# Orders of work around the state-space output and the second attention of a two-layer decoder

### What does this kernel compute?

```python
# layer 0: a gated state-space scan, then an attention with latent keys
y = ssd_scan(x, dt, A, Bm, Cm, D, dt_bias, z)
y = rmsnorm(y.reshape(Bb, L, D_INNER), out_norm_w)
x = layernorm(x + hidden_states + bitlinear(y, out_proj_w))
x = layernorm(x + latent_attention(x, ctx) @ W_o)
# the weights of layer 0's feed-forward are a table of 16 values read by index
gate, up = x @ lut[gate_idx], x @ lut[up_idx]
x = layernorm(x + (silu(gate) * up) @ lut[down_idx])
# layer 1: a state-space convolution, then an attention of 16 heads over 64 keys, 4 key groups
x = layernorm(x + s4d(x))
q = rmsnorm((x @ Wq + bq) per head); k = rmsnorm((ctx @ Wk + bk) per head); v = ctx @ Wv + bv
x = layernorm(x + (softmax(q @ k.T * scale + mask) @ v) @ Wo)
x = layernorm(x + fp8_blockwise_linear(x))
```

### What was edited?

It has five parts. The load of `w_q` (2 MB, the query weights of the second attention) is issued after the matmuls of `y`, the output of the first state-space scan, have ended, besides what it waited for before. One plane step moves from ahead of the transposition of `y_q` to behind the output projection. ScalarE copies the latent attention output (`latT`) ahead of the weight chunk 5. The two `values` matmul groups move from between the state-space convolution and the key sums to between the first scores and the attended values, with both copies now on ScalarE; the first key norm stands ahead of the copy of the transposed `x`, the second behind it. In the second attention the scores of the first half of the heads are computed ahead of the last quarter of the queries, VectorE follows in the same order, and of 62 `keep_warm` matmuls from there on (4, 4, 20, 14 and 20) 10 stay.

```diff
--- before.py
+++ after.py
@@ -66,8 +66,6 @@
 assert O0[OT] == INTER
 GW = KD * INTER
 IDXW = 2 * GW + OT * D
-WARM_S4, WARM_P2 = 16, 20
-
 REP_AT = (0, 2 * KD * O0[3], 2 * GW)
 REP_W = (REP_AT[1], 2 * GW - REP_AT[1], OT * D)
 DOWN_W = 384
@@ -627,7 +625,6 @@
 
             weights(4)
             values_out((0, 1))
-            weights(1)
             pe.wait_ge(done["y_q"], 1)
             k = claim("yqT", (done["yqT"], 1))
             for c in range(KI):
@@ -658,7 +655,7 @@
                 last.then_inc(mm[name], 1)
 
 
-            weights(1)
+            weights(2)
             x_transposed(1, x_a, 0, 1)
             k = claim("qc", (done["ql"], 1))
             chunks(ps[0:QC, k, 0:P], lambda q: w_dq[:, q, :], lambda q: xT[:, q, :], KD).then_inc(mm["qc"], 1)
@@ -721,7 +718,7 @@
 
             def values(a):
 
-                k = claim(("v2", a), (done["kv2"], 3) if a else (done["v2"], 1))
+                k = claim(("v2", a), (done["v2"], a + 1))
                 chunks(ps[:, k, :], lambda q: ctxT[:, q, a * P:(a + 1) * P], lambda q: w_v[:, q, :], KD).then_inc(mm["kv2"], 1)
 
             weights(1)
@@ -779,8 +776,6 @@
                 first = CONST["shift"][0] + Q * (B - 1 - l)
                 last = mmul(ps[:, k, 0:D], consts[:, first:first + P], s4m[:, l, :], start=(l == 0), stop=(l == B - 1))
             last.then_inc(mm["s4"], 1)
-            values(0)
-            values(1)
             for a in range(2):
                 pe.wait_ge(done["kv2"], a + 1)
                 k = claim(("ksum", a), (done["k2_r"], a + 1))
@@ -841,24 +836,22 @@
             query_squares(0)
             queries(2)
             query_squares(1)
+            pe.wait_ge(done["kT"], 1)
+            scores(0)
             queries(3)
+            query_squares(2)
             pe.wait_ge(done["kT"], 2)
-            scores(0)
             scores(1)
-            keep_warm(4)
-            query_squares(2)
-            keep_warm(4)
             query_squares(3)
-            keep_warm(20)
+            values(0)
             probs_transposed("p2T", "p2", 0)
-            keep_warm(14)
+            values(1)
             pe.wait_ge(done["p2T"], 1)
-            pe.wait_ge(done["kv2"], 3)
-            pe.wait_ge(done["v2"], 1)
+            pe.wait_ge(done["v2"], 2)
             attended(0)
             pe.wait_ge(load["w_o2"], loaded["w_o2"])
             claim("o2", (done["sum"], SUMS[5]))
-            keep_warm(WARM_P2)
+            keep_warm(10)
             heads_out(range(0, 1))
             probs_transposed("p2T", "p2", 1)
             heads_out(range(1, 4))
@@ -1091,9 +1084,9 @@
                     last = fn(k2s[:, a, e * B * SK:(e + 1) * B * SK], src, ACT.Square, bias=par("bk")[:, g:g + 1])
                 last.then_inc(done["kv2"], 1)
 
-            def values_out():
-                act.wait_ge(mm["kv2"], 4)
-                copy(v2[:, 1, :], ps[:, bank[("v2", 1)], :]).then_inc(done["kv2"], 1)
+            def values_out(a):
+                act.wait_ge(mm["kv2"], 3 + a)
+                copy(v2[:, a, :], ps[:, bank[("v2", a)], :]).then_inc(done["v2"], 1)
 
             def latent_out(n):
                 act.wait_ge(mm["lat"], n + 1)
@@ -1120,13 +1113,13 @@
             vo_out(2)
             vo_out(3)
             probs_out("p0T", "p0T", 1)
-            weights_out(5)
             for a in range(2):
                 act.wait_ge(mm["lat0"], a + 1)
                 for t in range(2):
                     last = copy(latT[:, :, :].rearrange("p m (b q) -> p m b q", b=B)[:, :, 2 * a + t, :],
                                 ps[:, bank[("lat0", a)], t * 256:(t + 1) * 256].rearrange("p (m q) -> p m q", q=Q))
                 last.then_inc(done["latT"], 1)
+            weights_out(5)
             ln_rstd(2)
             weights_out(6)
             xT_out(2)
@@ -1148,18 +1141,20 @@
             keys_out(0)
             keys_out(1)
             ln_rstd(4)
-            values_out()
-            for a in range(2):
+            def key_norm(a):
                 act.wait_ge(mm["ksum"], a + 1)
                 link(fn(k2s[:, a, :], ps[:, bank[("ksum", a)], :], ACT.Ln, scale=1.0 / HD, bias=eps[:, 1:2]))
                 fn(k2s[:, a, :], k2s[:, a, :], ACT.Exp, scale=-0.5).then_inc(done["k2_r"], 1)
+
+            key_norm(0)
             xT_out(4)
+            key_norm(1)
             def query_squares(n):
                 act.wait_ge(done["qh"], n + 1)
                 o = slice(HG * n, HG * n + HG)
                 fn(sq[:, :, o, :], qh[:, :, o, :], ACT.Square).then_inc(done["sq"], 1)
 
-            for n in range(4):
+            for n in range(3):
                 query_squares(n)
 
             def attended(n, t):
@@ -1181,9 +1176,12 @@
                 fn(o, o, ACT.Exp).then_inc(done["exp2"], 1)
 
             query_norm(0)
+            query_squares(3)
             exponentials(0)
             query_norm(1)
+            values_out(0)
             probs_out("p2T", "p2T", 0)
+            values_out(1)
             exponentials(1)
             for t in range(2):
                 attended(0, t)
@@ -1569,8 +1567,6 @@
             dve.wait_ge(done["plane"], WSTEPS - SIGN_STEPS)
             e4m3_scales(1, 4)
             scaled = chain(tt(f_w.rearrange("p (o n) -> p o n", n=P), wfb, f8s[:, 2, 0:4].unsqueeze(2).to_broadcast([P, 4, P]), ALU.mult))
-            dve.wait_ge(mm["kv2"], 3)
-            v.tensor_copy(v2[:, 0, :], ps[:, bank[("v2", 0)], :]).then_inc(done["v2"], 1)
             dve.wait_ge(mm["s4"], 1)
             ln_stats(ps[:, bank["s4"], 0:D])
             ln_apply(4, x_b, ps[:, bank["s4"], 0:D])
@@ -1585,9 +1581,6 @@
                 hs = slice(HG * n, HG * n + HG)
                 tt(qh[:, :, hs, :].rearrange("p b j q -> p j b q"), ps[:, bank[("q2", n)], :].rearrange("p (j b q) -> p j b q", j=HG, b=B),
                    par("bq")[:, hs].unsqueeze(2).unsqueeze(3).to_broadcast([P, HG, B, Q]), ALU.add).then_inc(done["qh"], 1)
-
-            for n in range(4):
-                queries(n)
 
             def query_norm(n):
                 dve.wait_ge(mm["ssq"], n + 1)
@@ -1606,10 +1599,14 @@
                 link(v.tensor_reduce(smx[:, 0, groups(n)], sm[:, groups(n), :], AX.X, ALU.max))
                 tt(sm[:, groups(n), :], sm[:, groups(n), :], spread(0, n), ALU.subtract).then_inc(done["sub2"], 1)
 
+            for n in range(3):
+                queries(n)
             query_norm(0)
-            shifted(0, masked_scores(0))
+            scored = masked_scores(0)
+            queries(3)
+            shifted(0, scored)
+            normalised("exp2", "p2", (0,))
             query_norm(1)
-            normalised("exp2", "p2", (0,))
             shifted(1, masked_scores(1))
             normalised("exp2", "p2", (1,))
             residual(5, "o2", x_b)
@@ -1812,6 +1809,7 @@
             get(sp, "w_v")
             sp.wait_ge(mm["xtok"], NK)
             sp.wait_ge(mm["G"], 2)
+            sp.wait_ge(mm["y"], 1)
             get(sp, "w_q")
             sp.wait_ge(mm["WVO"], 4)
             get(sp, "w_o2")
```

### What did one profiled run look like?

How to read it: one execution, slowest core, us unless ns; L and a number is a source line. 1 busy time by engine, 2 the same in 40 slices (tenths; PEclk the granted TensorE clock), 3 DMA queues, 4 the chain that set the end, 5 groups by cost and what they waited for, 6 DMA issues and landing times.

```text
span 212.6 us, 3689 instructions; the slowest of 8 cores (206.7 to 212.6 us)
## 1 busy us (share of the span) xinstructions
PE 158.2 (74%) x1440; PEld 113.7 (53%) x1440; DVE 131.5 (62%) x274; ACT 90.0 (42%) x179; POOL 70.0 (33%) x142
## 2 busy tenths in 40 slices
PE   0011939899089999397899976889999799999610
PEld 0001324454036579383488634487586499988500
DVE  0699999995998728475447890523635723770164
ACT  2350670599988657023212143044334722154000
POOL 2459890398498700688400030000000400000000
PEclk9999985999959999759699999969999999789975
DMA  5999979300691009999400063000000000000000
GB/s 152 269 303 341 344 201 147 72 3 0 90 159 21 0 11 288 277 270 166 83 0 3 0 247 151 0 0 3 3 0 0 0 3 2 3 2 0 0 0 25
DMA packets 4961, 19.33 MB, mean 91 GB/s; under 512 B 688, under 2 KB 1264, under 8 KB 4336
## 3 DMA queue, kind: packets, MB, share of 16 engines
q1 hardware_dynamic: 3216, 14.71, 21.9%
q0 software_dynamic: 1728, 4.39, 13.4%
HBM read 23.36 MB, written 0.13 MB: 110 GB/s over the span
## 4 chain that ended last, share of the span: by engine, by line
PE 64%; DVE 16%; ACT 10%; issue 5%; DMA 3%; SPq 0%; ACTq 0%; DVEq 0%
PE ps L425 13%; PE ps L492 11%; PE ps L457 8%; ACT arena L892 5%; DVE arena L1222 5%; PE ps L834 3%; PE ps L603 3%; DMA params<-in_early 3%; PE ps L626 2%; DVE arena L1219 2%; PE ps L566 2%; PE ps L673 2%; PE ps L548 2%; PE ps L815 2%; PE ps L698 2%
## 5 line engine op out<-in xcount | busy, mean ns | idle before, releaser
L895 ACT ACTIVATE arena<-ps 128x512 f32<-128x512 f32 (+4 forms) x33 | 14.9, 526 | 26.0 <-PE ps L434 15.0
L492 PE MATMUL ps<-arena,dmat 128*32 128x384 bf16 (+2 forms) x324 | 19.4, 379 | 6.2 <-ACT w_lut L895 5.9
L892 ACT ACTIVATE arena<-arena 128x512 f32<-128x512 f32 (+3 forms) x27 | 16.7, 632 | 13.9 <-DVE arena L1219 10.4
L457 PE MATMUL ps<-arena,cdiag 128*128 128x512 f32 x32 | 16.4, 657 | 0.5 <-ACT wql L895 0.5
L492 PEld LDWEIGHTS ps<-arena,dmat 128*32 128x32 bf16 x324 | 8.2, 102 | 14.9 <-ACT w_lut L895 6.3
L892 ACT ACTIVATE arena<-rep,consts 128x1840 bf16<-128x1840 bf16 x8 | 14.2, 1818 | 0.0
L1652 POOL TENSOR_TENSOR arena<-arena 128x512 f32<-128x512 f32 x2 | 2.9, 1464 | 34.1 <-ACT arena L892 34.1
L465 PE MATMUL ps<-wst,ones 128*128 128x1 f32 x4 | 0.9, 304 | 15.7 <-ACT arena L892 15.7
L1222 DVE TENSOR_SCALAR arena<-rep,consts 128x1536 bf16<-128x1536 bf16 (+2 forms) x19 | 11.5, 643 | 0.1
L425 PE MATMUL ps<-arena 128*128 128x512 bf16 (+3 forms) x48 | 9.6, 356 | 2.4 <-issue 1.8
L1686 POOL DMA_DIRECT2D rep<-in_idx x12 | 7.0, 590 | 12.7 <-DVE U L1222 12.7
(11 more groups left out here) (272 smaller groups left out, 419.2 us busy)
## 6 DMA issues: line engine op xcount, KB each, us to landing
w_o<-in_w_o SPq DMA_DIRECT2D x2, 2048.0 KB, 14.0
arena<-in_w_q SPq DMA_DIRECT2D x1, 2048.0 KB, 16.0
rep<-in_idx POOLq DMA_DIRECT2D x4, 384.0 KB, 14.0
rep<-in_idx POOLq DMA_DIRECT2D x4, 345.0 KB, 9.3
rep<-in_idx POOLq DMA_DIRECT2D x4, 343.0 KB, 9.7
arena<-in_w_in SPq DMA_DIRECT2D x1, 1288.0 KB, 10.7
U<-in_w_uqT SPq DMA_DIRECT2D x1, 768.0 KB, 13.1
arena<-in_w_qr SPq DMA_DIRECT2D x1, 768.0 KB, 6.7
```

Source lines behind the costliest of these rows:

```text
L457: last = mmul(ps[:, k, :].rearrange("p (b t) -> p b t", b=2), cdiag[:, DIAGS.index(c), q, :], xpre[:, c, :, q:q + S], start=(q == 0), stop ...
L492: last = mmul(ps[32 * g:32 * g + 32, bank[("w", c)], 0:w], dmat[:, 1 if signs else 0, m, p, :], plane[:, g, :], start=(m == 0 and p == 0), ...
L892: return nc.scalar.activation(out_, in_, func, **kw_)
L895: return nc.scalar.activation(out_, in_, ACT.Copy)
```

### What were the times without the change?

| | |
|---|---|
| median of 3 runs | 214.98 us (214.79 to 217.06) |
| the profiled execution's own time | 214.45 us |
| its span (slowest core, core 4) | 212.6 us |
| spans of the 8 cores | 206.7 to 212.6 us |
| mean granted TensorE clock of the cores | 0.908 (core 4) to 0.936 |
| TensorE busy | 158.2 us (74%) |
| VectorE busy | 131.5 us (62%) |
| ScalarE busy | 90.0 us (42%) |
| GpSimd busy | 70.0 us (33%) |
| chain that ended last, by engine | PE 64%, DVE 16%, ACT 10%, issue 5%, DMA 3% |

### What did the forecast say?

One chain through all stages, mostly TensorE with short hops to VectorE and ScalarE, sets the end. Gains on four gaps sum to 10.6 us, thus 204.4 us; with 1.4 us taken off, 205.8 us, between 202.8 and 209.5.

### What happened to the run time?

The kernel now needs 2.9% less time.

The changed kernel takes 207.85 us (median of 4 runs, 207.65 to 209.75), against 214.88 us for the kernel before (median of 4). The ratio is 0.971, with a 95% interval of 0.967 to 0.975: the medians lie 7.0 us apart, where 9.2 us were forecast. The ratio leaves out the slowest of the four runs of the kernel before (217.06 us) and so stands for about 6 us.

A forecast was written before the change was run, and what follows sets the result against it.

The forecast's parts named there:

- The stop in the matmuls of y: Matmuls of y: instructions come late behind the 2 MB w_q load; holding it back until y is done gains 3.3 us.
- slow remainder: Rest of the matmuls of y, at a granted clock of 0.50: about 0.9 us counted as gain.
- the loads issued before it may keep part of the stop: Matmuls of y: a caveat, without a size, that loads issued ahead of w_q may leave some of the 3.3 us stop.
- The plane step ahead of y_q: Transposition of y_q: it stands behind one plane step of 0.77 us; moving that step gains about 0.8 us.
- The copies of latT: Ahead of the output projection: copies stand behind a weight chunk's copy; inputs ready 1.8 us earlier, 1.7 us gained.
- The earlier x: Behind the state-space convolution: statistics start 2.3 us earlier, one key norm (1.3 us) leaves, xT ready about 4.0 us earlier.
- 3.9 us kept: Second attention: what is kept of xT's 4.0 us, with the values' 3.60 us of TensorE in gaps between scores and probabilities.
- the first scores 0.5 us earlier: Second attention: the first scores were to come 0.5 us earlier.
- The second exponentials: Second attention: the second half's exponentials wait a little for the second copy of values; no size given.
- The 1.4 us taken off for stalls and clocks: Whole kernel: 1.4 us off the gain for stalls that return with the moved load and for changed clocks.

The follow-up runs named there:

- the copies of latT alone: The kernel before with one part of the change alone, ScalarE copying latT ahead of the weight chunk 5: 214.61 us, ratio 0.995 (0.989 to 1.001).
- the second attention alone: The changed kernel with the load of w_q, the plane step and the copy of latT put back: 214.88 us, ratio 0.992 to the kernel before.

### Why was the prediction right in its direction and range, and where its steps failed?

**The main cause.** The transposed input of the second attention is ready 4.4 us earlier, because the two matmul groups of the values no longer stand between the state-space convolution and it, nor VectorE's copy of them and ScalarE's second key norm. Of this the second attention gives back 1.8 us, so 2.6 us are left: with the other parts of the change put back, the stretch from the feed-forward's sum to the end of the last layer norm took 51.2 us instead of 53.8 us. Beside it stand the copies of latT (-1.8 us in their stages), the moved plane step (-1.2 us) and the held-back load of w_q (-0.8 us). These make 6.5 us, the sum of the medians of the stages, beside the 7.0 us between the medians of the time. The agreement is closer than the evidence: in the profiled executions, of which the changed kernel's was the slowest of its four, the median core gained 4.9 us, mainly because low clocks behind the convolution took 1.6 to 3.4 us back on five of eight cores. The parts were found in the stages of the traces; the times of the copies of latT alone and of the second attention alone (ratios 0.995 and 0.992) have intervals that reach 1.00.

**The stop in the matmuls of y: the step that failed.** The prediction put the stop down to the 2 MB load of w_q and counted 4.2 us for its end with the slow remainder; 0.8 us came. Its mechanism was half right. TensorE's instructions do come late behind the loads, but w_q is not the load that matters most. With w_q held back the stop went from 2.40 to 1.98 us in the median, and the stage became 0.8 us shorter. With w_qr2, w_k and w_v (1.8 MB, issued 2.9 to 4.2 us ahead of y) held back too, the stop was gone on all cores, the stage took 5.9 us and the kernel 205.98 us. Whether holding back these three alone would do, with w_q early, was not tried. The DMA share was 0.96 to 1.04 in the window ahead of the stop, with w_q and without it: the queue was full already. The prediction's warning that "the loads issued before it may keep part of the stop" was the larger part. That the stop is a wait for instructions is shown on 56 cores of seven kernels: each stops behind the same 162nd matmul and goes on 0.9 to 1.6 us behind the end of one packet of 16 KB of instructions, which starts 3.5 to 5.8 us behind the first matmul. With the loads held back it started at 1.3 to 1.7 us, and no core stopped. The Trainium skill's page "Runtime: NRT & Kernel Launch" says under "Instruction fetch mechanics" that a sequencer refills its instructions in blocks of 16 KiB through a DMA queue of its own, and calls the cost "mostly hidden". The trace agrees on the size, and differs on the cost: beside a full queue the packet came too late for 1.7 to 3.5 us of TensorE in the kernel before.

**The plane step ahead of y_q: near the forecast size, for another reason.** Forecast were 0.8 us, from an earlier transposition of y_q, as TensorE reached it late behind a plane step of 0.77 us. That was so on three of the eight cores only (1.0, 0.5 and 0.3 us late, the most on core 4, whose rows the prediction read); on the others TensorE was there in time. With the step moved TensorE waits 0.5 to 1.5 us for y_q on every core, and on the four cores with a wait of 1.5 us the projection behind it ran at a low clock (0.50 over 3 us on cores 3 and 5). So the step from y_q to the projection's sum went from 1.83 to 2.00 us in the median. The gain is behind it, and that it came near the forecast is luck. With one plane step behind the projection TensorE waited 1.57 us for x_a, and on five of the eight cores a slow stretch followed; with two steps the wait was at most 1.05 us, and the stage lost at most 0.3 us on any core. Core 0, with a granted clock of 0.74 before, and after of 0.61 under y_q's projection and then of 0.97 to 1.00:

```profile
101.50:108.00 6.50, 5.93 (x47) 3.97 (x48) 2.13 (x4) 1.94 (x7) 3.21 (x11) 0.74 0.38 69
```

```profile
95.00:99.00 4.00, 3.31 (x32) 1.24 (x29) 1.85 (x5) 2.07 (x5) 3.45 (x16) 0.61 0.97 241
99.00:104.00 5.00, 4.78 (x52) 3.17 (x49) 2.07 (x4) 1.99 (x7) 4.12 (x16) 0.97 0.98 229
104.00:109.00 5.00, 5.00 (x52) 4.39 (x51) 3.02 (x5) 0.00 (x0) 0.39 (x2) 1.00 0.32 53
```

The median of the stage from x_a to the rotated queries is 5.3 us in all four kernels that have the moved step and issue w_k and w_v as before, and 6.6 to 6.9 us in all three that have not; it is over 6 us on none of the 32 cores with the step and on 18 of the 24 without. No run moved the step alone, but the changed kernel with w_q issued early (5.30 us) has nothing ahead of this stage that the runs with latT alone (6.85 us) and with the second attention alone (6.88 us) had not, but this step. That the longer wait makes the clock fall is likely but not shown, as six of the 24 cores had the wait and no fall.

**The copies of latT.** Forecast 1.7 us, measured 1.87 us in the stage, with the kernel that has this part alone showing the same 3.15 us.

**The earlier x, and what the attention gives back.** Forecast were 4.0 us for xT and 3.9 us kept. Measured are 4.4 us and 2.6 us. The forecast left out VectorE's conversion of the last weight matrix. Before, it began 2.1 us ahead of the end of xT's copy and was done 1.7 us ahead of the first queries, though its last piece ran beside GpSimd's product of the keys. Now that xT comes 4.4 us earlier, the conversion and the products stand side by side ahead of the first queries, which come 4.39 us behind xT instead of 2.90 us. With GpSimd's products cut to 16 of 512 columns it was 2.90 us again. The Trainium skill's page "SBUF — State Buffer" says under "Who interferes with whom" that a VectorE instruction in a mode that uses two ports contends with GpSimd for one shared pair of ports, and that the later one "fully blocks"; it names `tensor_scalar` among those that can. The rows agree in that a conversion of 0.42 us took 1.31 us beside a product of 1.34 us. At the first scores this is worth 1.5 us, where the forecast had the first scores 0.5 us earlier.

The rest of the 1.8 us is small as long as the clock holds. With the old order of the scores, the values between the probabilities and the warming matmuls taken out, full-clock stretches give 17.8 us from the first shifted scores to the sum behind the attention, where it was 17.2 us before: 0.6 us. The new order of the scores wins 0.3 us. 1.5, 0.6 and -0.3 us are the 1.8 us given back. The second exponentials do wait for the copy of the second values, as the prediction said, and by as little as it said: shifted scores to probabilities take 2.44 us instead of 2.34 us on five cores. With the order put back the kernel took 209.44 us, and there at least 1.4 us more are lost to a low clock on every core.

**The clock.** The 1.4 us taken off for stalls and clocks were needed, but as a lump whose parts were not foreseen. In the kernel before the stretch from the feed-forward's sum to the end of the last layer norm is 53.7 to 54.1 us on all cores. In the changed kernel it is 51.2 us on three, 52.8 us on three, and 54.5 us on the two that end last. On these two, the first values' matmuls ran 3.76 us, on core 3 1.96 us. Of the three with 52.8 us, core 2 had them at 3.61 us, and cores 3 and 4 a group of queries at 3.25 and 3.54 us instead of 2.03 us. The windows of core 1 and then of core 3:

```profile
174.00:178.00 4.00, 4.00 (x15) 2.54 (x14) 2.90 (x6) 0.86 (x3) 0.00 (x0) 0.59 0.01 2
178.00:182.00 4.00, 4.00 (x10) 1.97 (x8) 1.52 (x3) 1.20 (x2) 0.00 (x0) 0.56 0.00 0
```

```profile
174.00:178.00 4.00, 3.27 (x12) 1.46 (x11) 2.92 (x6) 2.32 (x6) 0.00 (x0) 1.00 0.01 2
```

A clock of 0.59 and 0.56 means the lower of the two levels, 1.2 GHz, for most of these windows. The second exponentials of the two last cores wait 3.4 us more for the values' copy.

The clock had fallen at this place before the change too, 14 to 18 us behind xT on five of the eight cores. There it met warming matmuls and cost 0.4 us at most. The 20 of core 4 took 2.29 us, on core 3, with no fall, 1.28 us:

```profile
184.00:186.00 2.00, 2.00 (x21) 2.00 (x22) 1.79 (x5) 0.42 (x2) 0.00 (x0) 0.50 0.03 8
```

```profile
183.97 2.29 PE L626 MATMUL ps<-identb 128*128 128x128 bf16 x20
```

In their place now stand the values, whose copies the second exponentials and the attended values wait for, so the same fall costs 1.6 to 3.4 us. What makes the clock fall there is open: with the values in this place it fell on two to five of the eight cores of five kernels, and on none of the kernel with GpSimd's products cut to 16 columns, which has no more warming matmuls than the changed one. The fall on the queries of cores 3 and 4, 6 to 10 us behind xT, is another. TensorE had waited 1.3 us for the first squares just ahead of it, as on all 40 cores of the five kernels that have this wait; nine of these 40 cores had such a fall on their queries, and none of the 24 cores without the wait. That the wait makes it fall is likely but not shown.

### What carries over to other kernels?

When an engine stops with nothing that it is seen to wait for while the DMA engines are full, look for its instruction packet and count all loads in flight, not the last one issued: hold back those that aren't needed soon. When a chain is shortened, look at what now falls side by side: here a VectorE conversion and a GpSimd product that had been harmless took back 1.5 of 4.4 us. Work that moves into a gap puts its own copies into the queue of the engine that copies its results out; that cost 0.1 us here while the clock held, and 3.4 us where it fell just there. Work that nobody waits for can hide a fall of the clock (0.4 us here); what replaces it pays for it. A sum of medians of stages says what an undisturbed core gains; compare it with the spans of all cores before taking it for the time.

### What did the runs show of the hardware that was not expected?

- A 16 KB instruction packet started 5.4 us behind the first matmul of its stage beside full queues (DMA share 1.04) and 1.64 us behind it beside near-empty ones (0.02). The stage took 7.0 to 10.1 us on the 56 cores of the seven kernels with the loads in flight, and 5.9 us on all 8 of the one without.
- All 56 cores stopped behind the same matmul, the 162nd of y, for 1.3 to 3.6 us, and went on 0.9 to 1.6 us behind the end of that packet.
- Where TensorE waited 1.57 us for x_a, 18 of 24 cores had a lower granted clock over the next 5 to 6.5 us (core 0 of the kernel before: 0.74), and the stage was 1.3 us longer in the median; where it waited 1.05 us or less, no core of 32 lost more than 0.4 us.
- Two VectorE pieces took 1.65 and 1.31 us beside GpSimd's products and 0.78 and 0.42 us without them.
- The same fall of the granted clock, 14 to 18 us behind xT, cost at most 0.4 us on warming matmuls (20 of them in 2.29 us instead of 1.28 us) and 1.6 us or more in the changed kernel on matmuls whose results were waited for (3.61 to 3.76 us instead of 1.96 us).
